# Projecting the first head pair's context keys and values during the selective scan, with ScalarE copies and a new order table, in a two-layer decoder kernel

## The chip, the cores and the metric

The kernel runs on all 8 cores of one Trainium2 chip. Each core computes 2 of the 16 batch elements, from its own inputs to its own outputs, and the cores exchange nothing. The metric is the device time in microseconds of the slowest core; lower is better.

The engines are called as in the profile: PE is TensorE, DVE is VectorE, ACT is ScalarE, POOL is GpSimd, SP is SyncE, and PEld is TensorE's weight load.

## The reference, cut to what matters

Two decoder layers of three blocks each, every block followed by a residual sum and a layer norm. All arithmetic is float32.

```python
x = ln(x + L0_attn(x))                 # stage A: windowed and latent attention
x = ln(x + L0_xattn(x, ctx))           # stage B: 3 rounds of slot attention with a GRU cell
x = ln(x + L0_ffn(x))                  # stage C: attention with routed values, 16 heads
x = ln(x + L1_attn(x))                 # stage D: selective scan over 256 steps
x = ln(x + L1_xattn(ctx, x, mask))     # stage E: cross-attention, the block that is touched
x = ln(x + L1_ffn(x))                  # stage F: 8 experts, the best one per token

def L1_xattn(ctx, x):                  # 256 queries, 1601 + 256 keys, 8 heads of 64
    xn, l = ln(ctx) * g_x + b_x, ln(x) * g_l + b_l
    q = l @ w_q
    k, v = split(concat([xn, l]) @ w_kv)
    out = softmax(q @ k.T / 8) @ v     # per head
    return ln(out @ w_out) * g_o + b_o
```

Of the 1857 rows of `concat([xn, l])` the first 1601 depend on the context alone. They are known long before stage E; only the last 256 need the output of stage D.

## The kernel before

A core works on its two batch elements ("sequences" 0 and 1, area0 and area1 in names with numbers) at once. Each passes through stages A to F, and one runs ahead of the other by about half a stage: here sequence 1. I call the one ahead the first and the other the second. PE, DVE, ACT and POOL each have one queue, and instructions wait in it for named marks (semaphores). A queue is strictly in order: whatever waits at its head holds up all that stands behind it.

The order of the queues is written out as a table, `TURNS`. Each sequence's work on an engine is a Python generator that stops at each `yield`. In the table "p3" lets sequence 0 go on by three steps on that engine, "q3" sequence 1; "h" and "k" stand for the late context work (marks H) of sequences 0 and 1, "s" for weight preparation, "m" and "n" for statistics of the context, and "w" for fillers. The table is made by a planner that is no part of the kernel.

Stages that matter here:

- **Late context (H).** POOL normalises the context tiles. `h_tensor` transposes them on PE into bank `ph`, and `h_scalar` copies them as columns 0 to 1600 of `kvT` (L1868, L1879).
- **Fillers.** `warm_tensor` (L1416) issues 128x128 matmuls of the identity with itself, whose results nobody reads. `KEEP_WARM` gives their number for each sequence: 193 and 0. In the trace each is two records.
- **Stage C.** DVE chooses experts, POOL weighs values (L1590), and 16 units of two heads follow: scores on PE (L1358), maxima on DVE (L1460), exponentials on ACT (L1543), transposes and products on PE (L1370, L1381), weighting on DVE (L1471), and sums by matmul with the identity into `ph` (L1406). ACT reads the last sums as mark `C.gT1` (L1574).
- **Stage D.** Scans on DVE (L1778), fed by decays that ACT exponentiates in groups of four (L1814), with products on DVE (L1769, L1787) and sums on PE (L1677). Its output projection on PE is L1670 and L1671. Bank `ph` is free here.
- **Stage E.** Heads go in four pairs. Of each pair the keys come in four parts of up to 512 columns (`e_keys`, L1890) and the values in four groups of up to four tiles (`e_values`, L1906); for each half of the queries there are four groups of scores (`e_scores`, L1943), each with two score reductions on DVE (L2072), then two exponentials on ACT (L2165), and transposes, copies and products tile pair by tile pair (L1958, L2174, L1972). Pair 0 is projected at the start of the stage: keys 0 and 1 are copied by DVE and 2 and 3 by ACT (L1899), values by ACT (L1917). `e_room` lets these steps alternate between bank 2 of `pf` and `ph`. Keys and values of pairs 1 to 3 are projected between the units of the pair before and copied by DVE.

Of the kernel before, what the change touches and what calls it, by code (L numbers as in the profile page):

```python
# [7 lines left out]
ACT = mybir.ActivationFunctionType  # L8
# [6 lines left out]
P = 128  # L15
# [5 lines left out]
KEEP_WARM = (193, 0)  # L21
# [20 lines left out]
    "vector":  # L42
# [22 lines left out]
    "pool":  # L65
        "p2 q2 h1 k3 h2 q8 p8",
}


# [2402 lines left out]
```

## Time and profile before

| what | us |
|---|---|
| median of 3 runs | 796.6 |
| lowest and highest of them | 796.18, 802.45 |
| the profiled execution | 800.53 |
| its span, slowest core (core 4) | 798.6 |
| spans of the other seven cores | 788.3 to 792.3 |

The profiled execution's time is 1.9 us above the span of its slowest core. Busy time of an engine counts each moment once. The granted clock is the share of TensorE's 2.4 GHz that it was given: 1.00 is 2.4 GHz, and a stretch at 1.2 GHz counts one half. A chain lists, in order of time, what ended each wait on the way to the last instruction.

### The profile page before, as it was taken

What the parts mean: (1) busy time and instruction counts of PE and PEld (TensorE: products, weight loads), DVE (VectorE), ACT (ScalarE), POOL (GpSimd) and SP (SyncE); (2) the same over time, 40 slices, a digit from 0 to 9 for tenths busy, and PEclk for the clock granted to TensorE, in tenths of its full rate; (3) what the DMA queues carried; (4) which work ended last, traced back from release to release, by engine and by line L of the source; (5) the groups of instructions that cost most, each with busy time, mean ns of one, the idle gap of its engine ahead of it and who ended that gap; (6) DMA issues with size and microseconds to landing.
All of it is one profiled execution on the core that took longest, in us unless ns stands there. A gap on an engine that the chain in (4) does not pass through costs nothing.

```text
span 798.6 us, 13152 instructions; the slowest of 8 cores (788.3 to 798.6 us)
## 1 busy us (share of the span) xinstructions
PE 721.2 (90%) x5058; PEld 540.6 (68%) x5058; DVE 551.1 (69%) x1249; ACT 372.4 (47%) x927; POOL 88.2 (11%) x55
## 2 busy tenths in 40 slices
PE   2899997999999899998888888999999999998974
PEld 1677676989878788997767555556655666775641
DVE  3977757766679997777888889775454455443287
ACT  0336565665754265433752155144464446447510
POOL 2000202000027428540000000000000000000000
PEclk9969979999999999999999999999999999999975
DMA  6740000000000000000000000000000000000000
GB/s 145 188 120 2 1 1 1 1 1 2 1 1 1 1 1 2 1 1 1 1 1 1 1 0 1 1 1 1 1 2 2 1 1 2 1 1 2 1 2 13
DMA packets 20923, 10.11 MB, mean 13 GB/s; under 512 B 5806, under 2 KB 20604, under 8 KB 20860
## 3 DMA queue, kind: packets, MB, share of 16 engines
q1 hardware_dynamic: 20860, 9.26, 4.7%
q8 instruction: 40, 0.66, 0.3%
q14 instruction: 23, 0.19, 0.1%
HBM read 9.00 MB, written 0.26 MB: 12 GB/s over the span
## 4 chain that ended last, share of the span: by engine, by line
PE 62%; DVE 24%; ACT 7%; issue 5%; DMA 1%; SPq 1%; DVEq 0%; ACTq 0%
PE ps L1958 7%; PE ps L1972 7%; PE ps L1943 6%; PE ps L1406 5%; PE ps L999 4%; PE ps L1008 4%; DVE area L1778 3%; PE ps L1906 3%; ACT area L2165 3%; PE ps L1890 2%; PE ps L1381 2%; DVE area L1471 2%; PE ps L661 2%; PE ps L692 2%; PE ps L1677 2%
## 5 line engine op out<-in xcount | busy, mean ns | idle before, releaser
L2174 ACT ACTIVATE area<-ps 128x512 f32<-128x512 f32 (+1 forms) x128 | 70.6, 569 | 114.9 <-PE ps L1958 114.8
L2072 DVE CUSTOM_DVE_ANT_0 area<-ps,area 128x512 f32<-128x512 f32 (+1 forms) x128 | 82.0, 684 | 60.6 <-PE ps L1943 60.6
L1590 POOL TENSOR_TENSOR area<-area 128x2048 f32<-128x2048 f32 x16 | 71.7, 4501 | 152.7 <-DVE area L1490 119.2
L1958 PEld LDWEIGHTS ps<-ident,area 128*128 128x128 f32 (+1 forms) x480 | 52.6, 140 | 48.4 <-issue 25.4
L1958 PE MATMUL ps<-ident,area 128*128 128x128 f32 (+1 forms) x480 | 74.0, 282 | 5.1 <-ACT area L2165 3.5
L1972 PE MATMUL ps<-area 128*64 128x128 f32 (+1 forms) x960 | 74.0, 282 | 0.2 <-ACT area L2174 0.2
L1943 PE MATMUL ps<-area 64*128 64x512 f32 (+1 forms) x256 | 65.4, 598 | 6.1 <-DVE area L2072 2.7
L1406 PE MATMUL ps<-ident,area 128*128 128x128 f32 x512 | 65.3, 283 | 0.0
L1972 PEld LDWEIGHTS ps<-area 128*64 128x64 f32 (+1 forms) x960 | 50.5, 135 | 19.3 <-issue 18.3
L1406 PEld LDWEIGHTS ps<-ident,area 128*128 128x128 f32 x512 | 61.9, 198 | 1.7 <-issue 1.2
L1543 ACT ACTIVATE c_prob<-ps,area 128x256 f32<-128x256 f32 x64 | 29.7, 470 | 65.2 <-DVE area L1460 63.4
L2165 ACT ACTIVATE area<-area 128x1857 f32<-128x1857 f32 x32 | 58.6, 1835 | 0.8 <-DVE area L2117 0.7
L1471 DVE TENSOR_TENSOR area<-area,ps 128x1024 f32<-128x1024 f32 x32 | 38.6, 1215 | 18.8 <-PE ps L1381 18.7
L1416 PE MATMUL ps<-ident 128*128 128x128 f32 x386 | 50.1, 277 | 0.0
L1416 PEld LDWEIGHTS ps<-ident 128*128 128x128 f32 x386 | 47.2, 192 | 4.2 <-issue 3.5
L1255 ACT ACTIVATE area<-ps,area 128x256 f32<-128x256 f32 (+1 forms) x78 | 36.3, 472 | 26.9 <-DVE area L1201 26.3
L1008 PEld LDWEIGHTS ps<-area 128*128 128x128 f32 (+1 forms) x312 | 39.4, 191 | 3.7 <-DVE area L1193 1.8
L999 PE MATMUL ps<-area 128*128 128x256 f32 (+1 forms) x156 | 39.5, 384 | 2.3 <-DVE area L1210 2.1
L1008 PE MATMUL ps<-area 128*128 128x129 f32 (+1 forms) x312 | 40.9, 276 | 0.3 <-DVE area L1193 0.2
L1201 DVE TENSOR_REDUCE area<-ps 128x2 f32<-128x512 f32 (+1 forms) x42 | 27.2, 650 | 17.4 <-PE ps L999 17.1
L1814 ACT ACTIVATE area<-area,d_A 128x255 f32<-128x255 f32 x64 | 27.0, 496 | 22.2 <-DVE area L1778 20.8
L1454 DVE TENSOR_REDUCE area<-area 128x256 f32<-128x2048 f32 x16 | 36.4, 2278 | 0.8 <-POOL area L1590 0.8
(347 smaller groups left out, 1342.4 us busy)
## 6 DMA issues: line engine op xcount, KB each, us to landing
area<-in_ctx SPq DMA_DIRECT2D x4, 768.0 KB
kvT<-in_L_ffn_Wq SPq DMA_DIRECT2D x1, 512.0 KB, 5.1
kvT<-in_L_ffn_Wk SPq DMA_DIRECT2D x1, 512.0 KB, 6.3
e_wkv<-in_L_xattn_w_kv SPq DMA_DIRECT2D x1, 512.0 KB, 4.1
f_we<-in_L_ffn_We SPq DMA_DIRECT2D x1, 512.0 KB
e_mask<-in_mask_BxS_bf SPq DMA_DIRECT2D x2, 200.1 KB, 7.8
X<-in_x SPq DMA_DIRECT2D x2, 128.0 KB, 3.0
kvT<-in_L_ffn_Wv SPq DMA_DIRECT2D x1, 256.0 KB, 6.1
```

The source lines that it names most:

```text
L999: o = pe.matmul(B_SCORES[g % 2][0:rows(m), S * (m % 2):S * (m % 2) + S], z.pT[:, P * m:P * m + rows(m)], z.qk, start=True, stop=True)
L1008: o = pe.matmul(pa[:, 1, S * j:S * j + P + 1], z.att[0:rows(m), m % B_RING, P * j:P * j + P], z.pw[0:rows(m), m % B_RING, :], start=m == 0 ...
L1406: m = pe.matmul(ph[:, P * c:P * c + P], z.prod[u % 2][:, r, 2 * c:2 * c + 2, :].rearrange("p e d -> p (e d)"), ident[:, :], start=False, s ...
L1416: pe.matmul(ph[:, S:S + P], ident[:, :], ident[:, :], start=True, stop=True)
L1471: mark(v, "vector", v.tensor_tensor(z.prod[u % 2], over(z.wn[:, u % 2, :, :].unsqueeze(3), [P, 2, CE, CD]), over(pc[:, 2, 0:P].rearrange(" ...
L1590: mark(g, "pool", g.tensor_tensor(z.e[n % 2].rearrange("p (h d e) -> p h d e", h=4, e=CE), over(z.mix[:, i, 4 * j:4 * j + 4, :].unsqueeze( ...
L1943: m = pe.matmul(pf[:, r, 0:hi - lo], SE.qT[64 * r:64 * r + 64, p, P * i:P * i + P], SE.kT[64 * r:64 * r + 64, lo:hi], start=True, stop=True)
L1958: m = pe.transpose(ph[0:erows(t), P * (2 * (t % 2) + r):P * (2 * (t % 2) + r) + P], SE.s[n % 2][:, r, P * t:P * t + erows(t)], ident[:, :])
L1972: m = pe.matmul(pf[64 * r:64 * r + 64, 2, P * i:P * i + P], SE.v[0:erows(t), t, 64 * r:64 * r + 64], SE.pT[g % E_RING][0:erows(t), t % 2, ...
L2072: mark(v, "vector", v.tensor_tensor_reduce(out=z.s[n % 2][:, r, lo:hi], in0=pf[:, r, 0:hi - lo], in1=z.neg[:, lo:hi], scale=1.0, scalar=z. ...
L2165: mark(a, "scalar", a.activation(z.s[n % 2][:, r, :], z.s[n % 2][:, r, :], ACT.Exp, bias=z.nmx[:, n, r:r + 1], accum_out=z.rs[:, n, r:r + ...
L2174: mark(a, "scalar", a.activation(z.pT[g % E_RING][0:q, 0:len(t), :, :].rearrange("p t r q -> p (t r q)"), ph[0:q, 0:2 * P * len(t)], ACT.C ...
```

## The change

Three context parts of pair 0 (keys of columns 0 to 1535, values of tiles 0 to 11) move out of stage E into the late work H. The new steps wait for `C.gT1`, after which `ph` and the key and value areas are free, and for the weights of E. Each of the three key matmuls is followed, after its copy by ACT, by four value matmuls, and these by their copy, all through `ph`. In stage E only the last key part (321 columns) and the last value group remain of pair 0, and DVE copies no more keys of pair 0. `KEEP_WARM` falls from 193 to 23, and the table of turns is new on every engine; in it sequence 0 runs ahead.

```diff
@@ -18,52 +18,52 @@
-KEEP_WARM = (193, 0)
+KEEP_WARM = (23, 0)
...
 TURNS = {
...
-        "p2 q2 h1 k3 h2 q8 p8",
+        "p2 q2 h1 k1 h2 k2 p8 q8",
...
@@ -164,6 +164,7 @@
         NU = EHP * TT
         EM = (ET + 1) // 2
         E_RING = 2
+        E_EARLY = 3
 
         FE = 8
 
@@ -1867,6 +1868,20 @@
                     for j, m in enumerate(tiles):
                         o = pe.transpose(ph[:, P * j:P * j + rows(m)], z.xn[0:rows(m), m, :], ident[0:rows(m), 0:rows(m)])
                     o.then_inc(*done("tensor", f"H.f_p{k}"))
+                yield
+                pe.wait_ge(*at("C.gT1"))
+                loaded(pe, "e")
+                for c in range(E_EARLY):
+                    lo, hi = E_PARTS[c]
+                    if c:
+                        yield
+                        pe.wait_ge(*at(f"H.v{c - 1}"))
+                    pe.matmul(ph[:, :], e_wkv[:, 0:P], kvT[:, lo:hi], start=True, stop=True).then_inc(*done("tensor", f"H.k_p{c}"))
+                    yield
+                    pe.wait_ge(*at(f"H.k{c}"))
+                    for j, t in enumerate(TC[c]):
+                        m = pe.matmul(ph[:, P * j:P * j + P], kvT[:, P * t:P * t + P], e_wkv[:, 512:512 + P], start=True, stop=True)
+                    m.then_inc(*done("tensor", f"H.v_p{c}"))
 
             def h_scalar(a):
 
@@ -1877,10 +1892,14 @@
                     a.wait_ge(*at(f"H.f_p{k}"))
                     lo, hi = P * tiles[0], min(P * tiles[-1] + P, SC)
                     mark(a, "scalar", a.activation(kvT[:, lo:hi], ph[:, 0:hi - lo], ACT.Identity, scale=e_ln[:, 0:1], bias=e_ln[:, 1:2]), f"H.f{k}")
-
-            def e_room(c):
-
-                return pf[:, 2, :] if c % 2 == 0 else ph
+                for c in range(E_EARLY):
+                    lo, hi = E_PARTS[c]
+                    yield
+                    a.wait_ge(*at(f"H.k_p{c}"))
+                    mark(a, "scalar", a.activation(SE.kT[:, lo:hi], ph[:, :], ACT.Copy), f"H.k{c}")
+                    yield
+                    a.wait_ge(*at(f"H.v_p{c}"))
+                    mark(a, "scalar", a.activation(SE.v[:, 4 * c:4 * c + 4, :].rearrange("p t n -> p (t n)"), ph[:, :], ACT.Copy), f"H.v{c}")
 
             def e_keys(pe, p, c, room, free):
 
@@ -1987,16 +2006,10 @@
 
                 z = SE
                 yield
-                loaded(pe, "e")
-                for c in range(2):
-                    e_keys(pe, 0, c, e_room(c), ("H.f3",))
-                    yield
                 pe.wait_ge(*at("E.l.x1"))
                 for i in range(TT):
                     o = pe.transpose(pf[:, 0, P * i:P * i + P], res[:, i, :], ident[:, :])
                 o.then_inc(*done("tensor", "E.lT_p"))
-                yield
-                e_keys(pe, 0, 2, e_room(2), ("E.k00",))
                 for g in range(2):
                     yield
                     if g == 0:
@@ -2005,12 +2018,13 @@
                         o = pe.matmul(pf[:, g, S * j:S * j + S], e_wq[:, P * (2 * g + j):P * (2 * g + j) + P], kvT[:, SC:KV], start=True, stop=True)
                     o.then_inc(*done("tensor", f"E.q_p{g}"))
                 yield
-                e_keys(pe, 0, EP - 1, e_room(EP - 1), ("E.lT", f"E.k0{EP - 3}"))
+                e_keys(pe, 0, EP - 1, ph, ("E.lT", f"H.v{E_EARLY - 1}"))
                 yield
                 e_scores(pe, 0, 0)
                 for c in range(EG):
-                    yield
-                    e_values(pe, 0, c, e_room(c), (f"E.k0{c + 2}",) if c < 2 else (f"E.v0{c - 2}",))
+                    if c == 0:
+                        yield
+                        e_values(pe, 0, EG - 1, ph, (f"E.k0{EP - 1}",))
                     if c + 1 < EP:
                         yield
                         e_scores(pe, 0, c + 1)
@@ -2086,9 +2100,6 @@
                 yield
                 v.wait_ge(*at("D.x1"))
                 yield from moments(v, "E.l", X, 1e-5)
-                for c in range(2):
-                    yield
-                    e_keys_copied(v, "vector", 0, c, e_room(c))
                 yield
                 yield from norm_vector_2(v, "E.l", X, res)
                 yield
@@ -2152,12 +2163,10 @@
                 loaded(a, "b")
                 a.wait_ge(*at("E.lT_p"))
                 mark(a, "scalar", a.activation(kvT[:, SC:KV], pf[:, 0, 0:S], ACT.Identity, scale=e_ln[:, 2:3], bias=e_ln[:, 3:4]), "E.lT")
-                for c in range(2, EP):
-                    yield
-                    e_keys_copied(a, "scalar", 0, c, e_room(c))
-                for c in range(EG):
-                    yield
-                    e_values_copied(a, "scalar", 0, c, e_room(c))
+                yield
+                e_keys_copied(a, "scalar", 0, EP - 1, ph)
+                yield
+                e_values_copied(a, "scalar", 0, EG - 1, ph)
                 for n in range(NU):
                     for r in range(2):
                         yield
```

Of the table of turns the diff above shows one engine; what the new order comes to is shown at three places.

PE at the start of the second sequence's scan, before (sequence 1 is the first: kvT1, area1; d_bc30 and area0 belong to the scan of the second):

```order
L1890 MATMUL ps<-kvT1,e_wkv 128x512 x2
L1416 MATMUL ps<-ident 128x128 x2
L1642 MATMUL ps<-area0,d_wbc 32x256 x2
L1646 MATMUL ps<-area0,d_wd 128x256 x4
L1416 MATMUL ps<-ident 128x128 x8
L1996 MATMUL ps<-ident,res1 128x128 x2
L1622 MATMUL ps<-d_bc30,d_sel 128x256 x2
L1890 MATMUL ps<-kvT1,e_wkv 128x512
L2005 MATMUL ps<-kvT1,e_wq 128x256 x4
L1890 MATMUL ps<-kvT1,e_wkv 128x321
L1943 MATMUL ps<-area1 128x512 x2
```

PE about a stage earlier in the program, after (sequence 0 is the first: kvT0; the rows of area1 are the second sequence's stage C, those with X0 and XT0 the first one's start of stage D):

```order
L1879 MATMUL ps<-kvT0,e_wkv 128x512
L1382 MATMUL ps<-area1 128x64 x4
L1359 MATMUL ps<-area1 128x256 x4
L1883 MATMUL ps<-e_wkv,kvT0 128x128 x4
L1371 MATMUL ps<-ident,c_prob1 128x128 x4
L1407 MATMUL ps<-ident,area1 128x128 x8
L1879 MATMUL ps<-kvT0,e_wkv 128x512
L1632 MATMUL ps<-ident,X0 128x128 x2
L1382 MATMUL ps<-area1 128x64 x4
L1638 MATMUL ps<-XT0,d_win 128x256 x2
L1883 MATMUL ps<-e_wkv,kvT0 128x128 x4
```

The keys and values that stood at the start of the first sequence's stage E now stand between units of the second sequence's stage C.

PE in the middle of the second sequence's scan, before (L1416 are fillers; area1 is the first sequence, in stage E; L1622, L1655 and L1677 belong to the scan):

```order
L1655 MATMUL ps<-d_bc30,d_sel 128x256 x2
L1622 MATMUL ps<-d_bc30,d_sel 128x256 x2
L1943 MATMUL ps<-area1 128x512 x2
L1416 MATMUL ps<-ident 128x128 x16
L1655 MATMUL ps<-d_bc30,d_sel 128x256 x2
L1622 MATMUL ps<-d_bc30,d_sel 128x256 x2
L1677 MATMUL ps<-area0,ident 128x512 x2
L1416 MATMUL ps<-ident 128x128 x3
L1958 MATMUL ps<-ident,area1 128x128 x4
L1677 MATMUL ps<-area0,ident 128x512 x2
L1655 MATMUL ps<-d_bc30,d_sel 128x256 x2
```

The same place after (now area0 is the first sequence; L1623, L1656 and L1678 belong to the scan, L1962 are scores, L1977 transposes, L1991 products, L1909 keys of pair 1):

```order
L1977 MATMUL ps<-ident,area0 128x128 x4
L1991 MATMUL ps<-area0 64x128 x4
L1962 MATMUL ps<-area0 128x512 x2
L1977 MATMUL ps<-ident,area0 128x128 x4
L1656 MATMUL ps<-d_bc31,d_sel 128x256 x2
L1623 MATMUL ps<-d_bc31,d_sel 128x256 x2
L1678 MATMUL ps<-area1,ident 128x512 x2
L1991 MATMUL ps<-area0 64x128 x4
L1909 MATMUL ps<-kvT0,e_wkv 128x512
L1678 MATMUL ps<-area1,ident 128x512 x2
L1656 MATMUL ps<-d_bc31,d_sel 128x256 x2
```

Fillers gave way to transposes and products of the first sequence's attention. Counted over the whole order up to the second sequence's last output projection of stage D, PE has issued of stage E, before and after: 14 and 20 score matmuls, 24 and 42 transposes, 16 and 38 products, 7 and 11 key matmuls, 15 and 31 value matmuls (early ones included), and 193 and 23 fillers. On DVE there stand, between the ends of the first and the second scan stage, 14 and 22 score reductions.

ACT after, where the first sequence's early copies stand (L1899 keys, L1902 values, both area0; L1544, L1552 and L1561 belong to the second sequence's stage C):

```order
L1561 ACTIVATE area1<-area1 128x8 x2
L1899 ACTIVATE area0<-ps 128x512
L566 ACTIVATE lnt0<-lnt0 128x2
L569 ACTIVATE lnt0<-lnt0 128x2
L1902 ACTIVATE area0<-ps 128x512
L1544 ACTIVATE c_prob1,area1<-ps,area1 128x256 x2
L1552 ACTIVATE area1<-ps 128x512
L1561 ACTIVATE area1<-area1 128x8 x2
L1899 ACTIVATE area0<-ps 128x512
L1902 ACTIVATE area0<-ps 128x512
```

The two copies of a part now stand behind exponentials and copies of the other sequence's stage C; before, there was none of this in that place.

## Rows read from the trace of the kernel before

**Rows 1.** The page: span, then busy time, share and count of every engine
```profile
span 798.6 us, 13152 instructions; the slowest of 8 cores (788.3 to 798.6 us)
PE 721.2 (90%) x5058; PEld 540.6 (68%) x5058; DVE 551.1 (69%) x1249; ACT 372.4 (47%) x927; POOL 88.2 (11%) x55
```

**Rows 2.** Span and mean granted clock of the slowest core and of one die
```profile
core 4: 798.6 us, clock 0.963
die 0 (median of its cores): 789.7 us, clock 0.979
```

**Rows 3.** Windows by stage, slowest core: start:end, length, busy per engine, clock, DMA
```profile
94.00:221.00 127.00, 117.69 (x751) 102.70 (x749) 83.72 (x237) 79.46 (x252) 10.98 (x4) 0.96 0.00 1
221.00:278.00 57.00, 50.70 (x362) 44.23 (x360) 50.45 (x63) 22.90 (x62) 31.36 (x7) 1.00 0.01 1
278.00:364.00 86.00, 83.33 (x666) 75.88 (x664) 67.67 (x93) 43.37 (x142) 40.38 (x9) 1.00 0.00 1
364.00:444.00 80.00, 68.53 (x445) 53.96 (x444) 68.60 (x92) 34.80 (x105) 0.00 (x0) 0.96 0.00 1
444.00:519.00 75.00, 66.42 (x356) 42.56 (x355) 64.31 (x114) 27.27 (x57) 0.00 (x0) 0.98 0.00 1
519.00:720.00 201.00, 199.34 (x1593) 128.34 (x1591) 106.22 (x313) 103.16 (x161) 0.00 (x0) 1.00 0.01 1
720.00:761.00 41.00, 36.45 (x370) 26.23 (x369) 13.87 (x57) 25.21 (x46) 0.00 (x0) 1.00 0.00 1
761.00:798.60 37.60, 22.32 (x64) 10.82 (x64) 30.15 (x83) 3.38 (x17) 0.00 (x0) 0.67 0.03 8
```

**Rows 4.** Same stretches, filler matmuls of line 1416 alone (PE, PEld)
```profile
94.00:221.00 127.00, 10.09 (x76) 9.96 (x76) 0.96 0.00 1
221.00:278.00 57.00, 19.88 (x158) 18.82 (x159) 1.00 0.01 1
278.00:364.00 86.00, 4.18 (x30) 3.44 (x28) 1.00 0.00 1
444.00:519.00 75.00, 13.90 (x111) 12.96 (x109) 0.98 0.00 1
```

**Rows 5.** Page, groups by line: xcount | busy us, mean ns | idle
```profile
L1943 PE MATMUL ps<-area 64*128 64x512 f32 (+1 forms) x256 | 65.4, 598 | 6.1 <-DVE area L2072 2.7
L1958 PE MATMUL ps<-ident,area 128*128 128x128 f32 (+1 forms) x480 | 74.0, 282 | 5.1 <-ACT area L2165 3.5
L1972 PE MATMUL ps<-area 128*64 128x128 f32 (+1 forms) x960 | 74.0, 282 | 0.2 <-ACT area L2174 0.2
```

**Rows 6.** Groups by line and shape, same columns
```profile
L1890 PE MATMUL ps<-kvT,e_wkv 128*128 128x512 f32 x48 | 24.8, 608 | 0.0
L1906 PE MATMUL ps<-e_wkv,kvT 128*128 128x128 f32 x224 | 33.5, 292 | 0.0
L2072 DVE CUSTOM_DVE_ANT_0 area<-ps,area 128x512 f32<-128x512 f32 x96 | 65.9, 729 | 43.9 <-PE ps L1943 43.9
L2072 DVE DVE_READ_ACCUMULATOR2_ANT area<- 128x1 f32 x128 | 10.7, 83 | 0.0
L1917 ACT ACTIVATE area<-ps 128x512 f32<-128x512 f32 x6 | 3.6, 594 | 10.8 <-PE ps L1906 10.8
L1814 ACT ACTIVATE area<-area,d_A 128x255 f32<-128x255 f32 x64 | 27.0, 496 | 22.2 <-DVE area L1778 20.8 <-DVE area L1733 1.4
```

**Rows 7.** First and last start of two lines: ns min/median/max, then us
```profile
L1756 DVE SCALAR_TENSOR_TENSOR area<-area,d_D,ps x4: 475/478/481, 443.2 to 515.2; 128x256 f32<-128x256 f32 x4
L1481 DVE COPY area<-ps x2: 692/692/693, 223.8 to 283.0; 128x512 f32<-128x512 f32 x2
```

**Rows 8.** Chain that ended last, 720 to 798 us: start, us, what
```profile
727.61 2.42 ACT area L2165 x3
...
771.94 3.80 PE ps L2220 x4
775.76 1.23 DVE area L2278
```

70 rows, old and new, of the table TURNS are left out of this document.

## The prediction

> **What bounds the kernel now.** I read the page's totals first, then the clock of the cores, then busy time by stage, and last the groups that the change moves. TensorE is busy 721.2 of 798.6 us, far ahead of DVE's 551.1 [rows 1], but the share is a mean over stages with different limits. By stage [rows 3]: up to 221 us the first sequence finishes stage B; from 221 to 278 it chooses experts while the second ends its B (the two stages C open at 223.8 and 283.0, the scans close with the rows at 443.2 and 515.2 [rows 7]). There PE's 50.7 us hold 19.88 us of fillers [rows 4], so real matmuls are 30.8 of 57 us, and DVE with 50.45 us sets the pace. From 278 to 364 both are in stage C and PE has 83.33 of 86 us. From 364 to 519, the scans, DVE has 132.9 of 155 us and PE 135.0, 16 us of it fillers. From 519 to 720 both are in attention and PE has 199.34 of 201 us: nothing is idle there, and a matmul taken out of it is a gain. After 761 comes a chain of short steps, PE 22.3 of 37.6 us at a mean clock of 0.67.
>
> So there are two currencies. Until 519 the path runs mostly over DVE, with fillers on PE; after it over PE. The change takes PE work from the second part into the first.
>
> **Part by part.** The sum is against the profiled span of 798.6 us; the execution it belongs to took 800.53, and the median of the runs is 796.6, so I take the difference off the median.
>
> 1. *Work taken out of the full stretch.* The second sequence's last scan projection closes the scans in both kernels. By the counts in the section on the change, PE has issued before it 6 more score matmuls, 18 more transposes, 22 more products, 4 more key and 16 more value matmuls. From [rows 5], at two trace records to a matmul (transposes: one): scores 65.4/128 = 0.51 us, transposes and products 74.0/480 = 0.154 us each. From [rows 6]: keys 24.8/24 = 1.03, values 33.5/112 = 0.30. Together 3.1 + 2.8 + 3.4 + 4.1 + 4.8 = 18.2 us. Only part of it is the early projection itself; the rest is one sequence's attention that can begin as soon as its stage does, since its keys lie ready. It is worth 18.2 us if the stretch is PE's, and nothing from the other side. I take **-18.2**, since 199.34 of 201 us are busy.
>
> 2. *What the scans pay.* On PE the 18.2 us take the room of the 16 us of fillers, so PE stays at some 137 of 155 us. DVE gets 8 more score reductions, 8 x (729 + 83 ns) = 6.5 us [rows 6], and loses the key copies. In the second scan it is busy 64.31 of 75 us [rows 3], so 10.7 us are waits that the reductions may fill: the cost lies between 0 and 6.5/0.86 = 7.6 us. I take the nearer half, **+3**. ACT's twelve early copies, at 594 ns each [rows 6], are 7.1 us for both sequences, beside 62 busy of 155 us: nothing on the path, as long as none of them stands behind a wait. Key copies on DVE, four in all, become ACT's. If this cover fails, it is a rival below.
>
> 3. *The end.* Before, both sequences end together: experts of the first (3.80 and 1.23 us [rows 8]) stand on the chain of the second. Now the first one's last stage lies beside the second's last units, so those 5.0 us leave the chain. But a sequence that is alone shows its exponentials: 2.42 us of ACT stand on the chain even now [rows 8], and for the last two units, with the wait behind them, I count up to 7.1 us more and at least none. Net between -5 and +7.1; **-1**.
>
> 4. *Up to 364 us.* Of 193 fillers 170 go, 44 of their 50.1 us, and the second sequence lags more behind the first, so that its rounds of B fill the first one's stage C. Where PE was full (278 to 364), going at DVE's share of the stretch before (50.45 of 57) would make the 86 us into 67.67/0.885 = 76.5, a gain of 9.5 us. On the other side, some 11 us of DVE steps of the second's B now fall into the first's stage C, which costs up to that. No row of before shows the new order; I take **0** between -9.5 and +11.
>
> 5. *The clock.* The slowest core's clock is 0.963 and die 0's 0.979, and it is 8.9 us longer [rows 2]: 0.016 x 798.6 = 12.8 us of clock cost 8.9, so 0.7 us for each. Windows in the scans stand at 0.96 and 0.98 even with fillers [rows 3]. With most of them gone I expect about 6.4 us more of lost clock, **+4.5**, between 0 and the rival below.
>
> Sum: -18.2 + 3 - 1 + 0 + 4.5 = -11.7 us; 796.6 - 11.7 = **785 us**, with 776 to 793 if the mechanism holds.
>
> **Rivals.**
>
> *A. The full stretch is not PE's.* PE is busy 199.34 of 201 us there, but its weight loads only 128.34 [rows 3], and pieces of ACT's exponentials stand on the chain [rows 8]. If what really ends each wait is the round from transpose to copy to product, only 128.34/201 = 0.64 of step 1 is gained: 11.6 us, 6.6 us less, **791.5 us**. Against it: two sequences alternate, and PE shows no gap. The Trainium skill (Perfetto Trace Analysis, Identifying the Most-Contended Engine) says that for TensorE the matmul busy share is no good measure of headroom, and that the share of weight loads should be read with the achieved arithmetic; by that rule the stretch has room left, which is this rival's time. The trace bears it out in the 64% alone.
>
> *B. The clock falls; slower than before.* The place is stages B to D, from 94 to 519 us. Fillers hold PE up in 221 to 278, where real matmuls are 54% of the time. Their mean clock is now 0.977 over 425 us (from the five windows). At 0.87 the loss is 45 us, times 0.7 = 32 us, 27 more than I counted: **812 us**. It eats the gains of steps 1 to 3 (16.2 us) from 23 us of additional lost clock on, that is below a mean of 0.92. For it: the core with the low clock is the slowest by 8.9 us. Against it: the scans, with the most idle time, get real matmuls for their fillers, and where fillers go, PE was not the limit. The Trainium skill (TensorE: Matmul & The Clock Gate, The HAM clock gate) calls the throttled state the default, which activity releases; by it cutting fillers is the risk of this change, and the sum above would turn into this rival's. The trace agrees as far as 0.67 in the sparse end [rows 3] goes.
>
> *C. The first part gains as well.* Step 4 at its good end (-9.5), and the reductions wholly in DVE's gaps (-3 against my sum): **772.5 us**. For it: 44 us of matmuls that nobody reads leave a queue that is strictly in order. Against it: the planner had put them where PE would wait.
>
> *D. The early steps hold PE up,* so the change doesn't do what it says. PE waits at each of twelve copies; one that stands behind a group of four decays (4 x 496 ns = 2.0 us [rows 6]) holds PE that long, and with it the other sequence's stage C. Half of them: 12 us, **797 us**. Against it: most copies stand between short rows of stage C, not behind decays.
>
> **How the numbers follow.** Forecast 0.42, A 0.18, B 0.18, C 0.18, D 0.04. About one per cent (8 us) is what a measurement can tell from no change, so the bounds are 788.6 and 804.6. The forecast's own range lies below 788.6 with 0.33 of its 0.42; with C and a little of A that makes 0.53 faster. The rest of the forecast, most of A and D and a weak B make 0.30 for the same, and the rest of B 0.17 for slower. The range for 8 in 10 reaches from just beyond C to just short of B: 770 to 808.
>
> **What would show it.** The stretch in which PE is full should be some 18 us shorter, with PE still near 99% there. If it is full for as long as before, or emptier, step 1 is wrong, by rival A. The scans together should take 155 to 163 us with no fillers. The early copies should not appear as waits of PE of over 1 us; if they do, D. The granted clock of most cores should stay above 0.97 overall; a value below 0.94 is B. The second sequence's stage F should run alone, and the first stage C should end near 364 us; if it ends before 355, C. My forecast is wrong if the time is above 793 or below 776.

## The result, and the profile after

The changed kernel runs at 0.9887 of the kernel before, 95% interval 0.9851 to 0.9924 (medians 792.5 and 799.5 us of 11 runs each): about 9 us of 796.6, where 11.7 were forecast. Comparisons leave out runs in which one die showed a lowered clock; of the experiment with the late projection in the new order only one run was left, so it is read by stages, on cores 0 to 5.

The page of the changed kernel, slowest core, and the clock of two cores and both dies (before: [rows 1, 2]):

```profile
span 790.5 us, 12471 instructions; the slowest of 8 cores (776.8 to 790.5 us)
PE 693.9 (88%) x4718; PEld 510.6 (65%) x4718; DVE 549.3 (69%) x1245; ACT 372.2 (47%) x931; POOL 88.8 (11%) x55
```

```profile
core 3: 780.1 us, clock 0.950
core 7: 790.5 us, clock 0.940
die 0 (median of its cores): 779.3 us, clock 0.951
die 1 (median of its cores): 785.3 us, clock 0.943
```

The slowest core of each kernel (4 before, 7 after) carries falls of the clock in the first 120 us that most others lack. So stages are compared on core 3, which lies near the median of the cores in both kernels, by the moments at which DVE sets its first mark in a stage: first C, second C, first D, second D, second E, stage F of the sequence that reaches it first, and of the other. Before (start:end, length, busy of PE, PEld, DVE, ACT and POOL, clock, DMA):

```profile
0.00:214.20 214.20, 186.98 (x1220) 152.74 (x1221) 150.20 (x445) 113.42 (x342) 16.51 (x39) 0.99 0.18 43
214.20:274.10 59.90, 53.65 (x390) 47.38 (x389) 53.32 (x64) 22.60 (x62) 32.33 (x8) 1.00 0.00 1
274.10:360.40 86.30, 82.19 (x652) 74.59 (x652) 67.97 (x92) 43.49 (x144) 39.34 (x9) 1.00 0.01 1
360.40:433.80 73.40, 63.23 (x425) 49.28 (x426) 64.76 (x87) 34.57 (x105) 0.00 (x0) 1.00 0.00 1
433.80:510.90 77.10, 68.51 (x369) 43.30 (x368) 65.71 (x122) 27.76 (x59) 0.00 (x0) 0.98 0.00 1
510.90:751.60 240.70, 234.00 (x1949) 153.86 (x1948) 119.01 (x361) 128.49 (x204) 0.00 (x0) 1.00 0.00 1
751.60:766.80 15.20, 11.20 (x40) 5.88 (x39) 12.43 (x41) 1.52 (x8) 0.00 (x0) 0.76 0.00 1
766.80:788.30 21.50, 10.62 (x22) 4.61 (x22) 16.99 (x43) 1.52 (x8) 0.00 (x0) 0.58 0.04 13
```

The same stages after:

```profile
0.00:197.90 197.90, 172.51 (x1119) 139.87 (x1120) 139.85 (x420) 101.59 (x307) 16.50 (x39) 0.97 0.18 47
197.90:276.70 78.80, 61.50 (x335) 49.85 (x334) 66.12 (x93) 34.93 (x108) 36.44 (x8) 0.82 0.00 1
276.70:355.30 78.60, 77.62 (x581) 69.03 (x580) 60.55 (x84) 40.91 (x131) 35.90 (x8) 0.96 0.00 1
355.30:439.70 84.40, 74.43 (x495) 57.53 (x493) 72.60 (x115) 41.25 (x119) 0.00 (x0) 1.00 0.00 1
439.70:514.80 75.10, 61.55 (x319) 33.26 (x318) 67.06 (x117) 31.95 (x62) 0.00 (x0) 0.93 0.00 1
514.80:729.20 214.40, 206.04 (x1712) 135.32 (x1712) 110.11 (x337) 110.85 (x177) 0.00 (x0) 1.00 0.01 1
729.20:757.90 28.70, 19.05 (x142) 12.39 (x142) 19.60 (x56) 9.28 (x23) 0.00 (x0) 0.92 0.02 6
757.90:780.00 22.10, 12.02 (x22) 5.49 (x22) 13.02 (x28) 1.11 (x6) 0.00 (x0) 0.58 0.02 6
```

Read the stages in three blocks. Up to the second C nothing is gained (274.1 and 276.7 us); the first sequence only runs further ahead. From there to the second E it is 236.8 and 238.1 us: the stretch before the first D is 7.7 us shorter, that behind it 9.0 longer, and DVE's busy time goes the same way: 7.4 us of it left the one stretch (67.97 to 60.55) and 9.2 came into the other two (130.47 to 139.66). Of the 9.2 us 5.2 are score reductions (their line alone, from the first D to the second E, before and after):

```profile
360.40:510.90 150.50, 9.31 (x28) 0.99 0.00 1
```

```profile
355.30:514.80 159.50, 14.52 (x44) 0.97 0.00 1
```

Another 4.2 us are steps of the second sequence's stage C, summed over the lines of that stage. From the second E to the end it is 277.4 and 265.2 us, 12.2 less: the whole gain. There PE's work up to the later F falls by 20.1 us (245.20 to 225.09; without the lines of stage F from 236.5 to 218.1, by 18.4), but the time by 12.8 only (255.9 to 243.1).

The difference of 7.3 us is idle time of PE, 10.7 us before and 18.0 after, and most of the growth lies behind the first F (4.0 to 9.65), where the second sequence is alone with its norms. PE's waits there, after (us, times, longest):

```profile
PE ps L2216 <- DVE X L577: 7.3, 1, 7.3
PE ps L2070 <- DVE c_prob L2095: 0.9, 1, 0.9
```

L2216 is the start of the second sequence's stage F; it waits for that sequence's norms, and by then the first one has no matmul left. How far it is from the last matmul of stage E (L2056 before, L2070 after) to the end stands in the two chains, before and after (start, us, what):

```profile
751.36 2.05 PE ps L2056 x16
```

```profile
747.41 2.06 PE ps L2070 x16
749.50 0.44 DVE res L2141
...
760.95 3.71 PE ps L2229 x4
...
766.88 3.71 PE ps L2229 x4
```

That is 34.9 us before and 30.6 after. The early copies, last, cost PE little (its waits at them on the slowest core; us, times, longest):

```profile
PE ps L1883 <- ACT area L1899: 0.7, 1, 0.7
PE ps L1879 <- ACT area L1902: 0.7, 1, 0.7
```

At the same two moments the weight loads (PEld) waited 1.5 and 0.9 us. On core 3 the early steps run from 347 to 371 us for the first sequence and from 427 to 439 us for the second: only the second's lie beside a scan, the first one's beside the second's stage C.

### The profile page after: what moved, and what is told of

Same layout as the page of the kernel before. It is cut to its first block, busy times and chain, and to the rows that moved or that the text cites. A ratio compares the mean times of both kernels' runs of the same rounds, so it can differ in the third digit from the quotient of the medians.

```text
span 790.5 us, 12471 instructions; the slowest of 8 cores (776.8 to 790.5 us)
## 1 busy us (share of the span) xinstructions
PE 693.9 (88%) x4718; PEld 510.6 (65%) x4718; DVE 549.3 (69%) x1245; ACT 372.2 (47%) x931; POOL 88.8 (11%) x55
## 4 chain that ended last, share of the span: by engine, by line
PE 36%; DVE 13%; issue 5%; ACT 4%; DVEq 0%; ACTq 0%
PE ps L1977 7%; PE ps L1991 6%; PE ps L1962 5%; DVE area L1779 3%; PE ps L1925 3%; PE ps L1407 3%; ACT area L2174 3%; PE ps L1909 2%; PE ps L1678 2%; DVE area L2086 2%; PE ps L1382 1%; DVE area L1472 1%; PE ps L2229 1%; DVE area L1770 1%; DVE area L1455 1%
## 5 line engine op out<-in xcount | busy, mean ns | idle before, releaser
L1977 PEld LDWEIGHTS ps<-ident,area 128*128 128x128 f32 (+1 forms) x480 | 53.2, 142 | 53.6 <-issue 29.0
L1977 PE MATMUL ps<-ident,area 128*128 128x128 f32 (+1 forms) x480 | 74.5, 284 | 8.9 <-ACT area L2174 6.8
L1991 PE MATMUL ps<-area 128*64 128x128 f32 (+1 forms) x960 | 74.3, 283 | 0.4 <-ACT area L2183 0.2
L1962 PE MATMUL ps<-area 64*128 64x512 f32 (+1 forms) x256 | 65.5, 604 | 9.1 <-DVE area L2086 6.2
L1407 PE MATMUL ps<-ident,area 128*128 128x128 f32 x512 | 67.7, 289 | 0.0
L1407 PEld LDWEIGHTS ps<-ident,area 128*128 128x128 f32 x512 | 64.6, 205 | 1.4 <-issue 1.4
L1991 PEld LDWEIGHTS ps<-area 128*64 128x64 f32 (+1 forms) x960 | 50.9, 136 | 18.2 <-issue 15.7
L1544 ACT ACTIVATE c_prob<-ps,area 128x256 f32<-128x256 f32 x64 | 29.8, 473 | 47.9 <-DVE area L1461 46.2
L1000 PE MATMUL ps<-area 128*128 128x256 f32 (+1 forms) x156 | 45.1, 423 | 2.8 <-DVE area L1211 1.9
L1009 PE MATMUL ps<-area 128*128 128x129 f32 (+1 forms) x312 | 42.7, 281 | 1.5 <-DVE area L1194 1.5
L1202 DVE TENSOR_REDUCE area<-ps 128x2 f32<-128x512 f32 (+1 forms) x42 | 27.3, 651 | 22.4 <-PE ps L1000 22.1
L1382 PEld LDWEIGHTS ps<-area 128*128 128x128 f32 x256 | 32.1, 196 | 9.3 <-issue 5.4
L1962 PEld LDWEIGHTS ps<-area 64*128 64x128 f32 x256 | 20.9, 189 | 26.6 <-issue 19.0
L1382 PE MATMUL ps<-area 128*128 128x64 f32 x256 | 33.5, 276 | 5.2 <-ACT area L1552 5.1
```

What stands on the lines that cost most here:

```text
L1000: o = pe.matmul(B_SCORES[g % 2][0:rows(m), S * (m % 2):S * (m % 2) + S], z.pT[:, P * m:P * m + rows(m)], z.qk, start=True, stop=True)
L1009: o = pe.matmul(pa[:, 1, S * j:S * j + P + 1], z.att[0:rows(m), m % B_RING, P * j:P * j + P], z.pw[0:rows(m), m % B_RING, :], start=m == 0 ...
L1382: m = pe.matmul(pc[:, 2, CD * c:CD * c + CD], ct_[u % 2][:, c, P * j:P * j + P], z.v[:, j, 4 * g + 2 * c + r, :], start=j == 0, stop=j == ...
L1407: m = pe.matmul(ph[:, P * c:P * c + P], z.prod[u % 2][:, r, 2 * c:2 * c + 2, :].rearrange("p e d -> p (e d)"), ident[:, :], start=False, s ...
L1962: m = pe.matmul(pf[:, r, 0:hi - lo], SE.qT[64 * r:64 * r + 64, p, P * i:P * i + P], SE.kT[64 * r:64 * r + 64, lo:hi], start=True, stop=True)
L1977: m = pe.transpose(ph[0:erows(t), P * (2 * (t % 2) + r):P * (2 * (t % 2) + r) + P], SE.s[n % 2][:, r, P * t:P * t + erows(t)], ident[:, :])
```

## The experiments

Stage lengths of each kernel's profile, medians of its cores: first C opens, then the time to the second C, to the first D, to the second E, to the later F, to the end, and the median span.

| kernel | first C | second C | first D | second E | later F | end | span |
|---|---|---|---|---|---|---|---|
| before | 215.1 | 59.8 | 86.3 | 150.5 | 255.9 | 21.4 | 789.2 |
| fewer_fillers | 215.5 | 59.7 | 87.9 | 155.6 | 255.7 | 21.9 | 798.0 |
| early_old_order | 215.3 | 59.9 | 88.4 | 154.3 | 254.5 | 22.2 | 793.8 |
| late_new_order (cores 0 to 5) | 197.2 | 78.5 | 78.4 | 163.9 | 252.2 | 22.0 | 791.3 |
| after | 198.0 | 78.7 | 77.9 | 160.1 | 243.1 | 22.1 | 781.4 |
| fillers_between_C | 198.9 | 81.6 | 76.7 | 160.8 | 243.7 | 22.1 | 784.0 |
| products_twice | 196.5 | 78.5 | 78.3 | 159.4 | 262.3 | 20.3 | 796.8 |
| reductions_twice | 198.9 | 78.5 | 77.8 | 174.6 | 243.1 | 22.0 | 795.1 |
| fillers_in_scan | 201.4 | 78.5 | 77.4 | 159.9 | 244.3 | 20.1 | 781.8 |
| tail_shared | 198.5 | 78.5 | 78.4 | 159.4 | 240.5 | 23.2 | 779.5 |
| fillers_at_end | 198.8 | 78.5 | 77.4 | 160.8 | 242.9 | 18.9 | 778.3 |

**The change in three pieces.** First the fillers alone, in the old order:

```diff
-KEEP_WARM = (193, 0)
+KEEP_WARM = (23, 0)
```

> The kernel before with its old order; only the number of fillers falls from 193 to 23. Theory (my step 4 at zero, fillers cost and give nothing): the time stays within 4 us of the kernel before. Rival B (the clock): the granted clock of the stretch between the first and the second stage C, 1.00 before, falls below 0.9, that stretch (59.9 us on core 3) grows by 4 to 10 us, and the whole is 6 to 15 us slower. Rival C (fillers held real work up): stage D of the first sequence, at 360.4 us on core 3, starts 5 us or more earlier, and the whole is 5 to 10 us faster.

Measured: 1.0159 of before, 1.0094 to 1.0224. Core 2, from the first to the second C and in the second scan:

```profile
215.30:275.00 59.70, 43.72 (x214) 35.50 (x213) 53.15 (x63) 22.52 (x62) 32.23 (x8) 0.76 0.00 1
436.20:518.40 82.20, 63.21 (x261) 34.53 (x260) 65.85 (x122) 27.54 (x59) 0.00 (x0) 0.88 0.00 1
```

Rival B holds in the sum and fails in the place. Nobody reads the fillers' results, and what the trace shows to get worse without them is the clock. Where the clock fell from 1.00 to 0.76 the stretch is as long as before (59.7), because DVE sets its pace; the second scan, where it fell from 0.98 to 0.88, takes 82.2 instead of 77.1 us.

Then the early projection on top of it, with the old order otherwise. The new steps of `h_tensor` and `h_scalar` are those of the change; for each sequence six turns stand behind the end of its stage C on PE and ACT (the piece of the table is PE's, sequence 1):

```diff
-q4 p3 q1 p2 q1 p4 q1 p1
+q4 p1 k1 p2 q1 k1 p2 k1 q1 p1 k1 p2 k1 p1 q1 k1 p1
...
-                    e_keys(pe, 0, c, e_room(c), ("H.f3",))
...
-                e_keys(pe, 0, 2, e_room(2), ("E.k00",))
-                    e_keys_copied(v, "vector", 0, c, e_room(c))
```

> The kernel before with 23 fillers and the early projection put into its old order: six steps for each sequence behind the end of its stage C on PE and ACT, empty steps where the keys and values of pair 0 were. Against the run with 23 fillers alone. Theory: the early projection is worth its own PE work where PE is full, that of the second sequence at least (3 key and 12 value matmuls, some 6.7 us) and part of the first one's: 5 to 10 us faster, and the last keys and values of pair 0 are copied some 15 us earlier in the first sequence. Rival (only the new order gains): within 3 us. Rival D (PE waits at the copies): slower by 3 to 10 us, with waits of PE at the early copies of over 1 us.

Measured: 1.0105 of before (1.0058 to 1.0152), 4.2 us by the median spans below the run without it, 1.7 us by the stages of the table added up: between theory and rival at best, and the intervals of the two ratios overlap. Core 2's second scan shows what it gives there:

```profile
439.60:516.00 76.40, 55.63 (x254) 29.56 (x253) 64.65 (x120) 27.89 (x60) 0.00 (x0) 0.89 0.00 1
```

At the same low clock (0.89) the scan is back at 76.4 us, with 7.6 us less of PE work. Three cores stand at 76.4, the other five at 78.6 to 79.1, where the run without the early steps has 80.0 to 82.3; the stretch ahead of it is 2.3 us longer by the median, and most of the early steps lie there. So the keys and values of pair 0 are part of what the low clock held up. From the second E on only 1.2 us are won: the steps that could move forward stay where the old order has them.

Last, the new order without the early projection:

```diff
+                for c in range(2):
+                    e_keys(pe, 0, c, e_room(c), ("H.f3",))
...
+                e_keys(pe, 0, 2, e_room(2), ("E.k00",))
```

> The changed kernel with its new order and 23 fillers, but the three parts of pair 0 projected at the start of stage E again (the steps behind stage C are empty). Theory: slower than the changed kernel by the projections that go back, 5 to 10 us, and the stretch from the end of the second scan to the end longer by 4 to 7 us. Rival (the new order makes the gain by itself): within 3 us of the changed kernel.

Measured: 3.8 us longer up to the second E, 9.1 behind it, 9.9 in the median span. The theory holds, and stronger than put. Part of it can come from how the steps were put back: keys 0 and 1 wait for `E.l.x1` here and ACT copies them, which was not so in the kernel before.

By these spans the early projection is worth 4.2 us in the old order and 9.9 in the new one, and the new order 6.7 without it and 12.4 with it. The stages of the table, added up, give 1.7 and 12.3, 4.1 and 14.7. The spans hold the early falls of single cores too, which differ from run to run, so the sizes are known to 2 or 3 us only; by both counts each piece is worth more with the other. The 170 fillers, for their part, cost 8.8 us by the spans when only they go (7.3 by the stages, 12.7 by the ratio).

**Is the last stretch PE's?**

```diff
-                for t in e_turned(n, j):
+                twice = 2 if n in (3, 4, 5) else 1
+                for t in e_turned(n, j):
...
+                        for b in range(twice):
```

> The changed kernel, in which the products of probabilities and values of units 3, 4 and 5 of both sequences are issued twice (their sums are counted twice). That is pure PE load off the chain of copies: 960 records of products take 74.3 us for 16 units, 4.64 us each, 6 units 27.9 us. Theory (the last stretch is PE's): the stretch from the second sequence's start of stage E to its start of stage F, 243.1 us, grows by 25 to 30 us. Rival A (the round of transposes, copy and products sets the pace, and PE has room): by less than 18 us, 0.64 of the load.

```profile
516.98:750.52 233.54, 227.04 (x2072) 156.92 (x2072) 110.13 (x337) 110.86 (x177) 0.00 (x0) 1.00 0.01 1
```

The stretch to the later F grew by 19.2 us, which lies between the two bounds and nearer to rival A's. But the load was smaller than I put it: PE's busy time rose from 206.04 to 227.04, by 21.0 us for 360 records. 19.1 us of time for 21.0 of work is 0.91, and PE is busy 97% of the stretch. By rival A less than 0.64 of it, 13.4 us, would show; it falls.

**Does DVE set the pace of the scans?**

```diff
+                    if seq == 0 and n < 2:
+                        mark(v, "vector", v.tensor_tensor_reduce(...), f"E.again{k}_{r}")
+                        v.wait_ge(*at(f"E.again{k}_{r}"))
```

> The changed kernel, in which DVE does the 16 score reductions of units 0 and 1 of the first sequence twice; they lie in the second sequence's scan. Load: 16 reductions of 0.68 us, each with a read of 0.08 us and a wait of DVE for itself, some 12 to 14 us. Theory (DVE sets the pace of the scans): the stretch from the first sequence's start of D to the second one's start of E, 160.1 us, grows by 10 to 15 us. Rival (the reductions fill waits of DVE, of which the second scan has 8 of 75 us): by less than 6 us.

```profile
441.61:531.27 89.66, 67.56 (x320) 35.70 (x318) 78.15 (x149) 32.09 (x62) 0.00 (x0) 0.83 0.00 1
```

The stretch grew by 14.5 us; DVE is busy 11.1 us more in it, and each doubled reduction has a wait of DVE for itself besides. Nothing of it was hidden; what the added wait alone costs was not measured apart. The theory holds.

**What lost clock costs.** Three runs add fillers to the changed kernel, at three places. Between the stages C ("x" are fillers of the second sequence):

```diff
-KEEP_WARM = (23, 0)
+KEEP_WARM = (23, 84)
-p9 q4 p1
+p9 q1 x16 q1 x16 q1 x8 q1 x4 p1
...
-q1 p7 q2 p3 q1 p2 q1
+q1 p1 x4 p1 x4 p1 x4 p1 x4 p1 x4 p1 x4 p1 q2 p1 x4 p1 x4 p1 q1 x4 p1 x4 p1 q1
```

> The changed kernel with 84 more fillers, of the second sequence, in PE's waits between the openings of the two stages C (210 to 285 us). Theory (the lost clock there costs time): the granted clock of that stretch, 0.82 on core 3, rises above 0.95, and the stretch from the first to the second C and on to the first D (157.4 us on core 3) shortens by 5 to 12 us, the whole to 770 to 780 us. Rival (DVE sets the pace, the clock costs nothing): the clock rises, the time stays within 2 us. Rival (fillers hold real work up): slower by up to 84 x 0.25 = 21 us.

```profile
198.80:280.10 81.30, 71.58 (x496) 62.80 (x496) 64.94 (x94) 34.93 (x108) 36.50 (x8) 0.96 0.00 1
280.10:356.80 76.70, 75.72 (x589) 67.31 (x587) 60.57 (x84) 40.92 (x131) 35.88 (x8) 1.00 0.00 1
```

The clock rose as expected and the stretch grew by 2.9 us (fillers stand ahead of real work in a strict queue); the next one, now at 1.00, gave 1.2 back. The whole: 0.9921 (0.9898 to 0.9945), no gain. As the fillers have a price of their own, the run shows that they bring nothing here, not that the lost clock is free. In the second scan:

```diff
-KEEP_WARM = (23, 0)
+KEEP_WARM = (23, 27)
-                        pe.wait_ge(*at("H.f3"))
+                        pe.wait_ge(*at("H.v2" if seq else "H.f3"))
...
-q1 p3 q3 p6 q3
+q1 x6 p1 x6 p1 x6 p1 q2 x6 q1 p4 x3 p2 q3
```

> The changed kernel with 27 more fillers, at PE's waits between 452 and 468 us in the second sequence's scan, where the clock falls (0.65 to 0.82 in windows of 10 us). Theory (there lost clock costs time, some 0.5 us for each us lost): the clock of the second scan, 0.91 to 0.93, rises to 0.97 or more, and the stretch from the first D to the second E shortens from 160.1 to 156 to 158 us. Rival (DVE sets the pace there too): within 1 us, or longer by up to 27 x 0.25 = 7 us, where fillers stand ahead of real work.

```profile
441.43:516.00 74.57, 64.92 (x374) 38.24 (x372) 67.14 (x117) 31.64 (x62) 0.00 (x0) 1.00 0.00 1
```

From 0.93 to 1.00 brought 0.5 us of 75.1; the stretch from the first D is 159.2 to 159.9 on every core, where it is 159.4 to 162.5 without. The rival holds within a us or two (whole: 0.9839, 0.9807 to 0.9872). At the end:

```diff
+                if seq:
+                    for _ in range(28):
+                        pe.matmul(ph[:, S:S + P], ident[:, :], ident[:, :], start=True, stop=True)
                 pe.wait_ge(*at("E.x1"))
```

> The changed kernel with 28 fillers of the second sequence on PE between its last matmul of stage E and its stage F, where PE stands idle for some 7 us and the clock falls (0.58 in the last 22 us; an expert matmul pair takes 3.7 us there against 1.98 at full clock). Theory (lost clock costs time only where PE's own matmuls stand on the chain, as here, and not between the two stages C): the clock of the last 22 us rises above 0.9 and they shorten by 2.5 to 4 us, the whole by as much. Rival (DVE's chain sets the end): within 1 us.

```profile
728.70:757.20 28.50, 25.04 (x198) 18.54 (x198) 19.62 (x56) 9.26 (x23) 0.00 (x0) 1.00 0.02 6
757.20:776.10 18.90, 8.35 (x22) 3.75 (x22) 13.00 (x27) 1.10 (x6) 0.00 (x0) 0.72 0.02 7
```

The end fell from 22.1 to 18.9 us; PE's work in it from 12.02 to 8.35, for the same 22 records. The clock's mean came to 0.72 only, not 0.9, but the matmuls on the chain were those that gained. How much is lost without them differs from run to run: with nothing changed at the end, it is 20.3 us in products_twice and 20.1 in fillers_in_scan, at a clock of 0.67 on most cores, so the gain lies between 1.2 and 3.2 us. The whole: 0.9844 (0.9796 to 0.9892).

**The lone end.** One run moves the first sequence's last expert matmuls and bias behind the second one's last matmul of stage E (the ends of the tables of PE, DVE and ACT):

```diff
-p1 q2 p1 q1 p1 q20
+p1 q16 p2 q7
...
-q1 p20 q44
+q1 p8 q21 p2 q11 p6 q8 p4 q4
...
-p1 q6 p2 q10
+p1 q14 p2 q2
```

> The changed kernel with another order at its end: the first sequence's last expert matmuls (2.0 us) and its bias (0.7 us) on PE behind the second sequence's last matmul of stage E, what follows them on DVE and ACT spread over the waits of the second one's stage F. Theory (the first one's stage F, pulled into the full stretch, takes PE from the second, which then stands idle for 7 us in its norms): the stretch from the second start of E to its start of F falls from 243.1 by 2 to 3 us, the end stays at 22 us, the whole is 2 to 3 us faster. Rival (the moved steps hold the second sequence's DVE chain up): within 1 us, or up to 3 us slower.

Measured: 2.6 us less to the later F, 1.1 more at the end, 1.5 together (whole: 0.9839, 0.9806 to 0.9872). The idle time can be filled, so it is the price that the theory names; DVE takes part of it back.

**Together.** The tail and the end's fillers in one kernel:

> The run with the shared tail, and 28 fillers between the second sequence's last matmul of stage E and its stage F. Theory (gains of two places add up): the stretch from the second start of E to its start of F at 240.5 us as with the shared tail, and the end 2 to 4 us shorter than its 23.2 us. Rival (with the clock up, the first sequence's steps on DVE, 6 us, stand uncovered in the second's chain): the end 22 us or longer, and no gain over the run with fillers at the end alone.

The end is 22.8 us and the whole 0.9849 (0.9804 to 0.9893): the rival holds, the two do not add. The fillers of scan and end together:

> The changed kernel with both sets of fillers that helped or did no harm: 27 at PE's waits in the second scan and 28 ahead of the second sequence's stage F. Theory (each takes away its own lost clock): the stretch from the first D to the second E 159 to 160 us on every core, where it is 159.4, 160.8 or 162.5 without, the end 18.9 us, the median core of a run 776 to 778 us and the whole 1.5 to 2.2% below the kernel before. Rival (the fillers in the scan only move the lost clock): the whole as with the fillers at the end alone, within 1 us.

0.9847 (0.9793 to 0.9900). The stretch from the first D to the second E takes 159.2 to 160.0 us on every core, as the theory had it, but the end is 20.5 us by the median (18.7 to 20.6), and the whole is that of the fillers at the end alone: the rival again. The version to keep is the one with fillers at the end: by its stages up to 3 us better than the changed kernel, while the intervals of the two ratios still overlap. One more tried to lift the slowest core, with 18 fillers in `a_tensor` ahead of the wait for `A.xT`:

> The run with fillers at the end, and 18 more fillers of the first sequence in PE's idle time between 11 and 16 us, ahead of the falls of the clock that single cores show at about 40 us (the cores with such a fall open their first stage C 5 to 9 us later, 205 to 207 us against 195 to 201). Theory (the idle start brings the clock down later): no core opens its first C after 203 us, and the slowest core gains 3 to 8 us on the run with fillers at the end alone. Rival (the falls come from elsewhere, at 92 to 116 us): the spread of the cores stays, the time is within 3 us of it.

Its first stages C open between 194.0 and 206.0 us, its ratio is 0.9853 (0.9809 to 0.9897): the theory falls, and where the early falls of single cores come from stays open.

## Why the prediction held, and where it did not

*Time.* 785 against some 787.6 (0.9887 of 796.6): the forecast's own case, within its 776 to 793. The sum holds better than its terms, and that is in part luck. On core 3 the time fell by 8.2 us. Step 3 came out 5 to 7 us worse than forecast, by how stage F is counted, and steps 2, 4 and 5, for which 7.5 us stood, measured 3.9 together up to the second E.

*Step 1, right in work and price, not in its mark.* Less PE work in the last stretch: 18.2 us counted, 20.1 measured (18.4 of stage E), and added work there cost 0.91 us for each. That the full stretch would be some 18 us shorter, with PE near 99%, was missed: 12.8 us up to the later F, and PE at 96% (206.04 of 214.40) where the same bounds had 97% before. The Trainium skill (Perfetto Trace Analysis, Identifying the Most-Contended Engine) would not take the matmul row as a measure of room; the runs here go by the matmul row (206 of 214 us, 0.91) and not by the weight loads (135 of 214 us).

*Step 3, the term that was mis-sized.* I put the end at -1. 20.1 us at 0.91 are 18.3, and 12.2 came out from the second E to the end, so step 3 measured +6.1, near its bad bound of +7.1; with the 18.4 us of stage E alone it is +4.5. Of the 5 us of the first one's experts 4.3 left the end (34.9 to 30.6), but those matmuls then stood in the full stretch, and the second sequence had nobody to fill its norms: 7.3 us. I had looked for that price at the exponentials. The shared tail, which fills a part of that time, takes 2.6 us off the stretch.

*Step 2, sized wrong, the sum right.* I let half of the reductions hide in DVE's gaps. Of those added in the run none did (0.69 of busy time to 0.91 us with the wait for each, so 5.5 to 7.3 for 8). The block from the second C to the second E is longer by 1.3 us only, as DVE's whole work in it rose by only 1.8 us (198.44 to 200.21): stage E's part of it grew by 5.5 us, while 5.7 us of stage C's moved ahead of the second C, where the first sequence now runs beside the second's stage B.

*Step 4, zero, as a sum.* The first D comes 5.1 us earlier on core 3, which looks like rival C, and is given back behind it. But that 170 fillers leave at no price is wrong for the old order: alone they cost 8.8 us. What they would give in the new order no run shows in full; 84 and 27 of them, put back at two places, gained nothing and 0.5 us on core 3.

*Step 5, wrong twice.* I expected 6.4 us of lost clock at 0.7 each. The dies' medians fell from 0.979 and 0.978 to 0.951 and 0.943, 22 and 27 us of the span, and most of it has no price that the runs could find. 0.82 instead of 1.00 between the stages C is 14 us of lost clock, and raising it to 0.96 gained nothing; in the kernel before, the same stretch takes 59.7 us at 0.76 and 59.8 at 1.00. It costs where PE's own matmuls are the chain: 1.2 to 3.2 us at the end, where the clock stood at 0.58 before the change too. What the 0.97 of the first 198 us cost was not tested. My mark for the clock, over 0.97, was missed, and the reading of price from one slow core misled me: that core loses its time before 120 us, where PE is nearly always busy.

*Rivals.* A is closer than it looks: 12.8 us of time for 20.1 of work is 0.64, its very share. The doubled products speak against it (0.91), and so does the place of the missing 7.3 us, mostly idle time behind the first F and not in the full stretch. B is real for the fillers alone; in the changed kernel the fillers put back ahead of the end gained 2 to 3 us on single cores at most. C's mark, the first C over before 355 us, was just missed on core 3 (355.3), missed on the slowest core (363.0) and met on four others, and its gain was not there. D: two waits of PE for copies on the slowest core, 0.7 us each, under the 1 us I allowed; D falls.

## What to carry to other kernels

Ask of lost clock, of a filler or of a saved microsecond on which engine's chain it lies in that very stage: in the kernel before, 14 us of lost clock in a stretch at DVE's pace cost nothing (59.7 and 59.8 us), and a few matmuls at half clock on the last chain cost 1 to 3. Work taken from a full engine counts nearly in full, but follow it to the end of the program, since the sequence that is last pays for every wait that the other used to fill. A projection moved early paid little here (1.7 to 4.2 us) until the order behind it was moved up too.

## What had not been expected of the hardware

Matmuls issued twice in a row with the same operands took 58 ns of PE's busy time per added record (21.0 us for 360), against 77 ns on the mean of the products; the stretch grew by 53 ns for each. Single cores lose the clock within the first 120 us and open their first stage C 5 to 9 us later than the median core: in nine of the fourteen profiled executions, the kernel before among them, and in each of the nine the slowest of the eight cores is one of these. So it decides the metric; the one run that tried to move it did not.
